# Another prologue and last stage, rows of padding left out of a convolution, one place for normalised rows, and ten places for gathered corners

## The chip, the cores and the metric

The kernel runs on one core of a Trainium2 chip. The metric is the device time of one execution in microseconds: 3787.99 is the median of three runs before the change (3777.88 to 3793.22).

## What is computed

x has 8 images of 256 channels and 56 x 56 pixels, in float32. Two layers are applied, each on the group-normalised input (32 groups) and with the input added to its result:

```python
x = x + _L0_conv_ref(_gn(x), ...)   # offsets and masks from 7x7 depthwise + 1x1, then a 3x3 deformable convolution
x = x + _L1_conv_ref(_gn(x), ...)   # 1x1 over x and its upsampled Haar details, batch norm, relu
```

The first layer computes, for each of nine taps at each pixel, an offset in y and x and a mask; reads the four neighbours of the place it points to; weighs and sums them; and multiplies by a 256 x 256 weight for each tap. Pixels outside of the image count as nought, in the 7 x 7 convolution (padding 3) too. The second layer's batch norm runs over all images, so that nothing can be stored as a result before the last y is known.

## The kernel before

The work goes through 56 stages (G), seven to an image (NG), each of eight rows of pixels (448, GP). Stage s has nine taps k, and for each of them three or four tiles of 128 pixels, 32 to a stage.

**Gathers.** GpSimd issues one indirect DMA for each tile (L372): 128 rows of 4 KB, the four corners with 256 channels, into one of nine places (SLOTS) in `slots`. It waits until VectorE has combined the tile that had the place (`combined`). ScalarE multiplies the first corner (L814), VectorE adds the other three (L554) into one of eight places of `comb`; TensorE transposes the tile (L996), ScalarE copies it out and scales it (L829), and TensorE multiplies by the tap's weights (L1007).

**Offsets.** Window f (eight rows with three above and below) is convolved with the 7 x 7 kernels and the 1 x 1 together: `z_rows(f, ky)` (L962 to L977) issues 12 matmuls of 480 columns (L972) for each kernel row ky. Weights and inputs are each split in a high and a low half of float32r. Window s + 2 is convolved during stage s, a kernel row at a tap. The rows of x for it come to `raw`, which has two places; ScalarE normalises them in place (L766), moves the window on by eight rows and copies the high half (L770 to L789), and VectorE subtracts to have the low half (`split`, L465 to L476). Rows of padding are kept at nought by L779, L788, L471 and L473, and are convolved like the others. From z, the convolved rows, TensorE makes offsets and masks for each pixel (`offsets`, L982), and VectorE the indices and weights (`cells`, `weights`).

**The shift.** Since the gathers read x before it is normalised, the normalisation's shift is added apart: for the next image in its fifth and sixth stage (s % 7 of 4 and 5). VectorE waits for TensorE in `mask_shift` (L450) and again, behind ScalarE's L876, in `split_shift` (L456).

**Second layer.** Seven stages behind, TensorE makes the details at half resolution (`half_rows`, L1033, 32 matmuls of 112 columns) and the 1 x 1 of x (`second_layer`, L1043) into one bank, `y_ps`; VectorE upsamples and adds into `ybuf`, which has one place for each half of the channels (L582 to L605). SP stores it (L290). Seven such steps are left when the last stage ends.

**The end.** The result is made in 32 units of 128 channels and half an image: SP loads y and x1 of a unit (L321, L322), ScalarE normalises y (L934), VectorE adds (L747), SP stores (L343). There is room for seven units; four are loaded ahead of the last seven steps of y, three when the last y is stored, and the others as places come free.

**The prologue.** SP issues x's first image (for its statistics), 15 small loads, then rows of x and weights (L237 to L301). VectorE makes the statistics, then the products of the 7 x 7 and 1 x 1 weights (L622), rounds them and has the low half (L632, L634). TensorE convolves window 0, sums the taps of w_def (L1065, 36 matmuls), and makes the offsets of stage 0. VectorE combines the second layer's weights (L657 to L666) before it computes the first cells. Window 1 follows, then stage 0.

The order of each engine's instructions is written out by hand, and each engine takes its own in that order: an instruction that waits holds up all behind it. The loads and stores of SP go out in order too.

```python
for s in range(G):
    if s + LAG + 1 < G:
        load_raw(s + LAG + 1)
```

## Time and profile before

| | us |
|---|---|
| median of three runs | 3787.99 |
| the profiled execution | 3781.84 |
| its span, first to last instruction | 3780.0 |
| TensorE (PE) busy | 3474.4 |
| VectorE (DVE) busy | 3003.3 |
| GpSimd (POOL) busy | 2237.4 |
| ScalarE (ACT) busy | 1917.8 |

The span has three parts: up to 93.69 us the prologue; up to 3527.9 the stages; and then the last y and the result, in which TensorE stops at 3603. Shares of the span mix these parts. PE is TensorE's matmuls, PEld its weight loads, SPq the queue of SyncE (SP). A row of a timeline ends with the time for which the engine was idle before it and with what it waited for.

### The profile page before, as it was taken

What the parts mean: (1) busy time and instruction counts of PE and PEld (TensorE: products, weight loads), DVE (VectorE), ACT (ScalarE), POOL (GpSimd) and SP (SyncE); (2) the same over time, 40 slices, a digit from 0 to 9 for tenths busy, and PEclk for the clock granted to TensorE, in tenths of its full rate; (3) what the DMA queues carried; (4) which work ended last, traced back from release to release, by engine and by line L of the source; (5) the groups of instructions that cost most, each with busy time, mean ns of one, the idle gap of its engine ahead of it and who ended that gap; (6) DMA issues with size and microseconds to landing.
All of it is one profiled execution on the core that took longest, in us unless ns stands there. A gap on an engine that the chain in (4) does not pass through costs nothing.

```text
span 3780.0 us, 48254 instructions
## 1 busy us (share of the span) xinstructions
PE 3474.4 (92%) x15668; PEld 2443.7 (65%) x15668; DVE 3003.3 (79%) x7900; ACT 1917.8 (51%) x4220; POOL 2237.4 (59%) x1806
## 2 busy tenths in 40 slices
PE   5999999999999999999999999999999999997800
PEld 4666667767767677767777667766776667774500
DVE  4888778888887888888888788888888788878542
ACT  1555555545455555554555455555555454544332
POOL 2667666666666666656566666666666566667100
PEclk9999999999999999999999999999999999999955
DMA  5798888979898888888888888888989798888489
GB/s 184 270 341 303 309 309 299 323 275 327 298 325 294 307 305 311 301 298 291 320 307 312 277 313 315 297 293 307 340 281 325 255 315 297 309 279 299 172 346 414
DMA packets 348907, 1137.96 MB, mean 301 GB/s; under 512 B 36976, under 2 KB 108272, under 8 KB 348528
## 3 DMA queue, kind: packets, MB, share of 16 engines
q0 software_dynamic: 254464, 924.96, 69.8%
q1 hardware_dynamic: 94192, 209.91, 14.6%
q8 instruction: 126, 2.06, 0.2%
q14 instruction: 125, 1.02, 0.1%
HBM read 1057.65 MB, written 77.07 MB: 300 GB/s over the span
## 4 chain that ended last, share of the span: by engine, by line
PE 77%; DMA 8%; DVE 8%; POOL 4%; issue 2%; ACT 1%; SPq 0%; DVEq 0%; ACTq 0%
PE bank L1007 33%; PE bank L972 23%; PE bank L996 9%; PE bank L1033 5%; DVE comb L554 4%; PE bank L1043 4%; POOL slots L372 4%; DMA slots<-in_table,idx 4%; DMA result<-slots 1%; DMA result<-x1r 1%; PE bank L982 1%; DMA result<-comb 1%; DMA result<-upad 1%; PE bank L1023 1%; DMA result<-w_def 1%
## 5 line engine op out<-in xcount | busy, mean ns | idle before, releaser
L372 POOL DMA_INDIRECT slots<-in_table,idx x1792 | 2229.0, 1244 | 1272.2 <-DVE comb L554 796.7
L554 DVE SCALAR_TENSOR_TENSOR comb<-slots,wts,comb 128x256 f32<-128x256 f32 (+1 forms) x5376 | 2176.1, 477 | 252.8 <-ACT comb L814 243.3
L1007 PE MATMUL bank<-samp,w_def 128*128 128x448 f32 x4032 | 1610.8, 543 | 0.0
L1007 PEld LDWEIGHTS bank<-samp,w_def 128*128 128x128 f32 x4032 | 757.5, 192 | 587.5 <-issue 569.6
L814 ACT ACTIVATE comb<-slots,wts 128x256 f32<-128x256 f32 (+1 forms) x1792 | 812.6, 510 | 454.7 <-DMA slots<-in_table,idx 452.7
L829 ACT ACTIVATE samp<-bank,nrm_n 128x448 f32<-128x448 f32 (+1 forms) x1008 | 584.0, 608 | 872.5 <-PE bank L996 869.8
L972 PE MATMUL bank<-win_h,w_zh 128*128 128x480 f32 x1568 | 643.8, 411 | 11.8 <-DVE slots L637 6.2
L972 PE MATMUL bank<-win_h,w_zl 128*128 128x480 f32 x1568 | 598.6, 382 | 0.0
L972 PE MATMUL bank<-win_l,w_zh 128*128 128x480 f32 x1568 | 596.7, 381 | 0.0
L996 PE MATMUL bank<-ident,comb 128*128 128x128 f32 x3584 | 486.6, 277 | 60.1 <-DVE comb L554 37.5
L996 PEld LDWEIGHTS bank<-ident,comb 128*128 128x128 f32 x3584 | 414.3, 142 | 193.5 <-issue 120.0
L972 PEld LDWEIGHTS bank<-win_h,w_zh 128*128 128x128 f32 x1568 | 297.3, 190 | 58.3 <-issue 10.0
L972 PEld LDWEIGHTS bank<-win_l,w_zh 128*128 128x128 f32 x1568 | 297.5, 190 | 47.3 <-issue 10.0
L972 PEld LDWEIGHTS bank<-win_h,w_zl 128*128 128x128 f32 x1568 | 296.3, 189 | 46.6
L1033 PEld LDWEIGHTS bank<-x1r,w_l 128*128 128x128 f32 x1792 | 209.5, 192 | 11.3 <-issue 7.9
L1033 PE MATMUL bank<-x1r,w_l 128*128 128x112 f32 x1792 | 209.4, 273 | 2.2 <-ACT x1r L840 2.2
L1043 PE MATMUL bank<-x1r,w_l 128*128 128x448 f32 x448 | 191.9, 551 | 12.7 <-DVE ybuf L602 12.7
L589 DVE SCALAR_TENSOR_TENSOR vert<-upad 128x120 f32<-128x120 f32 x224 | 53.1, 277 | 178.7 <-ACTq L864 156.1
L851 ACT COPY upad<-bank 128x112 f32<-128x112 f32 x112 | 22.9, 257 | 264.4 <-PE bank L1033 264.4
L1043 PEld LDWEIGHTS bank<-x1r,w_l 128*128 128x128 f32 x448 | 83.9, 192 | 93.6 <-issue 73.7
L831 ACT ACTIVATE samp<-bank,nrm_n 128x64 f32<-128x64 f32 x448 | 140.5, 314 | 0.0
L572 DVE SCALAR_TENSOR_TENSOR x1r<-bank,bias_s,xres 128x448 f32<-128x448 f32 x112 | 71.5, 680 | 77.8 <-PE bank L1007 77.5
(131 smaller groups left out, 1697.0 us busy)
## 6 DMA issues: line engine op xcount, KB each, us to landing
slots<-in_table,idx POOLq DMA_INDIRECT x1792, 6.5
xres<-in_x SPq DMA_DIRECT2D x56, 448.0 KB, 7.8
x_d<-x1r SPq DMA_DIRECT2D x56, 448.0 KB, 10.7
y_d<-ybuf SPq DMA_DIRECT2D x112, 224.0 KB, 6.5
ahead<-in_x SPq DMA_DIRECT2D x49, 448.0 KB, 5.0
raw<-in_x SPq DMA_DIRECT2D x40, 448.0 KB, 9.2
slots<-y_d SPq DMA_DIRECT2D x15, 784.0 KB, 7.5
slots<-x_d SPq DMA_DIRECT2D x10, 784.0 KB, 9.1
```

Source lines behind the costliest of these rows:

```text
L372: pool.indirect_dma_start(slots[0:rows, t % SLOTS, :, :].rearrange("p a c -> p (a c)"), None, table.rearrange("e a c -> e (a c)"), bass.In ...
L554: ins = v.scalar_tensor_tensor(comb[0:rows, t % COMBS, :], slots[0:rows, t % SLOTS, corner, :], wts[0:rows, s % RING, corner // 2, corner ...
L572: v.scalar_tensor_tensor(x1r[:, s % X1S, m, :], out_ps[(2 * s + m) % 3][:, 0:GP], bias_s[:, m:m + 1], xres[:, m, :], ALU.add, ALU.add).the ...
L589: last = v.scalar_tensor_tensor(o[:, :, odd, :], u[:, j * UR + 1:j * UR + 1 + UR, :], 3.0, u[:, j * UR + 2 * odd:j * UR + 2 * odd + UR, :] ...
L814: a.mul(comb[0:rows, t % COMBS, :], slots[0:rows, t % SLOTS, 0, :], wts[0:rows, s % RING, 0, 0, col:col + 1]).then_inc(product, 1)
L829: last = a.mul(samp[:, n % 3, c, 0:width], samp_ps[c][:, 0:width], scale)
L831: last = a.mul(samp[:, (n + 1) % 3, c, FULL * P:GP], samp_ps[c][:, GP:512], scale)
L972: ins = t.matmul(z_ps[:, 0:ZW], w[:, c, ky, h, :], win[:, c, ky:ky + ROWS, ZS * h:ZS * h + ZX], start=(ky == 0 and h == 0 and c == 0 and i ...
L996: ins = t.transpose(samp_ps[c][:, i * P:(i + 1) * P], comb[:, (s * TILES + place) % COMBS, c * P:(c + 1) * P], ident[:])
L1007: ins = t.matmul(out_ps[(2 * s + m) % 3][:, 0:GP], w_def[:, c, k, m * P:(m + 1) * P], samp[:, n % 3, c, :], start=(k == 0 and c == 0), sto ...
L1033: ins = t.matmul(off_ps[:, UCOL + m * UR * UH:UCOL + (m + 1) * UR * UH], w_l1[:, c, 1 + q, m * P:(m + 1) * P], pix[:, q // 2, q % 2], star ...
L1043: ins = t.matmul(y_ps[:, 0:GP], w_l1[:, c, 0, m * P:(m + 1) * P], x1r[:, h % X1S, c, :], start=(c == 0), stop=(c == CH - 1))
```

## The change

- **Prologue.** Five small loads go out from ScalarE's queue, the others from SP's. VectorE makes the products of the weights before the statistics; ScalarE does the rounding, in two halves. TensorE sums the taps ahead of window 0; the offsets of stage 0 follow window 0, window 1 comes behind them. VectorE combines the second layer's weights while window 0 is convolved. ScalarE prepares window 2 within stage 0 instead of before it.
- **Padding.** `z_rows` leaves out the rows of padding: in an image's first window the kernel rows 0, 1 and 2 have 5, 6 and 7 rows to convolve, in its last the rows 4, 5 and 6 have 7, 6 and 5. In the first window the kernel row 3 comes first, since that one writes all rows. The instructions that kept padding at nought go.
- **raw** has one place: a load waits until VectorE has split the window before.
- **SLOTS** is 10.
- **Last stage.** y alternates between `ahead` and `ybuf`, and between two banks; six units are loaded from ScalarE's queue when the last tile is combined, two by SP when the last tap is done, three behind the last y.

The diff, cut (names of semaphores and the places of counters left out):

```diff
@@ -38 +38 @@
-SLOTS = 9
+SLOTS = 10
@@ -54 +54 @@
-PARTS = 7
+EARLY, MIDDLE, PARTS = 6, 8, 11
@@ -109 +109 @@
-        raw = sb("raw", [P, 2, CH, FIRST_ROWS, W])
+        raw = sb("raw", [P, CH, FIRST_ROWS, W])
@@ -213 +214 @@
         def tail_unit(n):
...
-            piece = [slots_flat[:, i * QP:(i + 1) * QP] for i in range(5)]
-            piece += [w_def_flat[:, 0:QP], w_def_flat[:, QP:2 * QP], comb_flat[:, 0:QP], samp_flat[:, 0:QP]]
-            piece += [x1r_flat[:, i * QP:(i + 1) * QP] for i in range(4)] + [upad_flat[:, 0:QP]]
-            return piece[2 * (n % PARTS)], piece[2 * (n % PARTS) + 1]
+            of_y = [slots_flat[:, i * QP:(i + 1) * QP] for i in range(6)]
+            of_x1 = [w[:].bitcast(F32).rearrange("p c k h n -> p (c k h n)")[:, i * QP:(i + 1) * QP]
+                     for w in (w_zh, w_zl) for i in range(2)]
+            of_x1 += [win[:].bitcast(F32).rearrange("p m h w -> p (m h w)")[:, 0:QP] for win in (win_h, win_l)]
+            of_y += [w_def_flat[:, 0:QP], comb_flat[:, 0:QP]]
+            of_x1 += [w_def_flat[:, QP:2 * QP], samp_flat[:, 0:QP]]
+            of_y += [x1r_flat[:, i * QP:(i + 1) * QP] for i in (0, 2)] + [upad_flat[:, 0:QP]]
+            of_x1 += [x1r_flat[:, i * QP:(i + 1) * QP] for i in (1, 3)] + [w_l1[:].rearrange("p m a o -> p (m a o)")[:, 0:QP]]
+            return of_y[n % PARTS], of_x1[n % PARTS]
+        def y_is_late(h):
+            return h >= G - NG and (h - G + NG) % 2 == 0
+        def y_place(h):
+            return ahead if y_is_late(h) else ybuf
+        def y_bank(h, m):
+            return z_ps if h >= G - NG and m == 1 else y_ps
@@ -238 +254 @@
-                (dw_tmp, dw),
-                (pw_s[:], pw),
-                (dwb_s[:], dwb),
-                (pwb_tmp, pwb[None, :].broadcast_to((P, NO))),
+                (onehot, onehot_in),
+                (first_c[:], first_in),
+                (mask[:], mask_in),
+                (sel[:], sel_in),
...
-                (gavg[:], gavg_in),
-                (sel[:], sel_in),
...
-                (first_c[:], first_in),
-                (mask[:], mask_in),
-                (onehot, onehot_in),
...
-                sp.dma_start(dst, src).then_inc(consts_loaded, 16)
+                sp.dma_start(dst, src).then_inc(tables_loaded, 16)
...
             def load_raw(f):
...
-                if f >= 2:
-                    sp.wait_ge(split_done, f - 1)
...
+                if f >= 1:
+                    sp.wait_ge(split_done, f)
@@ -287 +298 @@
-                    sp.dma_start(y_v[b, :, m, j * GP:(j + 1) * GP], ybuf[:, m, :]).then_inc(y_stored[m], 16)
+                    sp.dma_start(y_v[b, :, m, j * GP:(j + 1) * GP], y_place(h)[:, m, :])\
+                        .then_inc((y_late if y_is_late(h) else y_stored)[m], 16)
+            def load_unit(n):
+                b, m, cols = tail_place(n)
+                to_y, to_x1 = tail_unit(n)
+                sp.dma_start(to_y, y_v[b, :, m, cols]).then_inc(in_y[n % PARTS], 16)
+                sp.dma_start(to_x1, x1_v[b, :, m, cols]).then_inc(in_x1[n % PARTS], 16)
...
-            load_raw(1)
...
-            load_raw(2)
...
+            load_raw(1)
+            load_raw(2)
@@ -315 +333 @@
-            def load_unit(n):
-                b, m, cols = tail_place(n)
-                to_y, to_x1 = tail_unit(n)
-                sp.dma_start(to_y, y_v[b, :, m, cols]).then_inc(in_y[n % PARTS], 16)
-                sp.dma_start(to_x1, x1_v[b, :, m, cols]).then_inc(in_x1[n % PARTS], 16)
-            sp.wait_ge(x1_ready, 2 * G)
-            sp.wait_ge(combined, TILES * G)
...
-            for m in range(CH):
-                sp.wait_ge(y_stored[m], 16 * (G - NG))
-            for i in range(2):
-                sp.wait_ge(x1_stored[i], 16 * (G // 2))
-            for n in range(4):
+            for n in range(EARLY, MIDDLE):
...
-                sp.wait_ge(y_stored[m], 16 * G)
+                sp.wait_ge(y_stored[m], 16 * (G - NG + NG // 2))
+                sp.wait_ge(y_late[m], 16 * (NG - NG // 2))
+            for i in range(2):
+                sp.wait_ge(x1_stored[i], 16 * (G // 2))
...
-            for n in range(4, PARTS):
+            for n in range(MIDDLE, PARTS):
@@ -349 +358 @@
         @block.gpsimd
         def _(pool):
...
-            nc.gpsimd.memset(dwb_wide.rearrange("p f c n -> p (f c n)"), 0.0)
+            nc.gpsimd.memset(dwb_wide.rearrange("p f c n -> p (f c n)"), 0.0).then_inc(cleared, 1)
...
+            for wide in (v_main, t_wide):
+                nc.gpsimd.memset(wide[:].rearrange("p a k -> p (a k)"), 0.0)
...
-            for wide in (v_main, t_wide):
-                nc.gpsimd.memset(wide[:].rearrange("p a k -> p (a k)"), 0.0)
@@ -467 +476 @@
-                if f % NG == 0:
-                    v.memset(win_l[:, :, 0:PAD, :].bitcast(F32), 0.0)
-                elif f % NG == NG - 1:
-                    v.memset(win_l[:, :, KEPT + rows:WR, :].bitcast(F32), 0.0)
@@ -597 +602 @@
-                if h >= 1:
+                if y_is_late(h):
+                    if h > G - NG:
+                        dve.wait_ge(y_late[m], 16 * ((h - G + NG) // 2))
+                elif h > G - NG:
+                    dve.wait_ge(y_stored[m], 16 * (G - NG + (h - G + NG) // 2))
+                elif h >= 1:
...
-                v.tensor_tensor(ybuf[:, m, :], y_ps[:, 0:GP], resized[:].rearrange("p r w -> p (r w)"), ALU.add)\
+                to = y_place(h)[:, m, :]
+                v.tensor_tensor(to, y_bank(h, m)[:, 0:GP], resized[:].rearrange("p r w -> p (r w)"), ALU.add)\
...
-            for m in range(CH):
-                dve.wait_ge(x0_loaded[m], 16)
-                for j in range(NG):
-                    last = v.bn_stats(st_n[:, m, j, :], x1r[:, j, m, :])
-            last.then_inc(setup, 1)
-            dve.wait_ge(setup, 1)
-            n_start(0)
-            dve.wait_ge(consts_loaded, 15 * 16)
...
+            dve.wait_ge(consts_loaded, 5 * 16)
@@ -619 +623 @@
-                if c == 0:
-                    n_var(0)
...
+            for m in range(CH):
+                dve.wait_ge(x0_loaded[m], 16)
+                for j in range(NG):
+                    last = v.bn_stats(st_n[:, m, j, :], x1r[:, j, m, :])
+            last.then_inc(setup, 1)
...
-            n_end(0)
-            v.tensor_copy(w_zh[:], w_z).then_inc(setup, 1)
...
-            v.tensor_tensor(w_zl[:], w_z, w_zh[:].bitcast(F32), ALU.subtract).then_inc(setup, 1)
-            split(0)
+            n_start(0)
+            for c in range(CH):
+                dve.wait_ge(w_rounded, c + 1)
+                last = v.tensor_tensor(w_zl[:, c], w_z[:, c], w_zh[:, c].bitcast(F32), ALU.subtract)
+                if c == 0:
+                    n_var(0)
+            last.then_inc(setup, 1)
...
+            n_end(0)
+            dve.wait_ge(tables_loaded, 10 * 16)
@@ -648 +659 @@
+            split(0)
+            dve.wait_ge(cleared, 2)
...
+            split(1)
...
-            split(1)
...
+            combine(0, 1)
...
-            combine(0, 1)
...
@@ -775 +788 @@
-                    if f >= 1:
-                        a.mul(win_h[:, :, 0:PAD, :], ident_zero(f), 0.0)
@@ -784 +795 @@
-                if j == NG - 1:
-                    a.mul(win_h[:, :, KEPT + rows:WR, :], ident_zero(f), 0.0)
@@ -875 +881 @@
+            for dst, src in (
+                (dw_tmp, dw),
+                (pw_s[:], pw),
+                (dwb_s[:], dwb),
+                (gavg[:], gavg_in),
+                (pwb_tmp, pwb[None, :].broadcast_to((P, NO))),
+            ):
+                act.dma_start(dst, src).then_inc(consts_loaded, 16)
...
+            a.activation(bn[:, 0, 2:3], eps_s[:, 0:1], ACT.Sqrt, bias=eps_s[:, 0:1], scale=1.0)
+            act.wait_ge(setup, 1)
+            for c in range(CH):
+                a.copy(w_zh[:, c], w_z[:, c]).then_inc(w_rounded, 1)
...
-            act.wait_ge(consts_loaded, 15 * 16)
+            act.wait_ge(cleared, 2)
+            act.wait_ge(tables_loaded, 10 * 16)
...
-                a.copy(w_sum[:, i, :], samp_ps[i % 2][:, 0:C]).then_inc(sums_copied, 1)
+                a.copy(w_sum[:, i, :], (samp_ps[0], samp_ps[1], y_ps)[i][:, 0:C]).then_inc(sums_copied, 1)
+            normalise_raw(1)
...
-            normalise_raw(1)
...
-            normalise_raw(2)
-            move_window(2)
@@ -901 +918 @@
+                    if s == 0 and k == 0:
+                        normalise_raw(2)
+                        move_window(2)
@@ -920 +940 @@
+            act.wait_ge(combined, TILES * G)
+            act.wait_ge(split_done, G)
+            act.wait_ge(z_ready, G)
+            images = -(-EARLY // 4)
+            for m in range(CH):
+                act.wait_ge(y_stored[m], 16 * NG * images)
+            for i in range(2):
+                act.wait_ge(x1_stored[i], 16 * NG * images // 2)
+            for n in range(EARLY):
+                b, m, cols = tail_place(n)
+                to_y, to_x1 = tail_unit(n)
+                act.dma_start(to_y, y_v[b, :, m, cols]).then_inc(in_y[n % PARTS], 16)
+                act.dma_start(to_x1, x1_v[b, :, m, cols]).then_inc(in_x1[n % PARTS], 16)
@@ -959 +992 @@
-            def z_rows(f, ky):
-                if ky == 0:
+            def z_rows(f, turn):
+                j = f % NG
+                ky = (PAD, 0, 1, 2, 4, 5, 6)[turn] if j == 0 else turn
+                top = max(PAD - ky, 0) if j == 0 else 0
+                end = min(ROWS + PAD - ky, ROWS) if j == NG - 1 else ROWS
+                if turn == 0:
@@ -969 +1007 @@
-                            ins = t.matmul(z_ps[:, 0:ZW], w[:, c, ky, h, :],
-                                           win[:, c, ky:ky + ROWS, ZS * h:ZS * h + ZX],
-                                           start=(ky == 0 and h == 0 and c == 0 and i == 0),
-                                           stop=(ky == KS - 1 and h == 1 and c == CH - 1 and i == 2))
...
+                            ins = t.matmul(z_ps[:, top * ZX:end * ZX], w[:, c, ky, h, :],
+                                           win[:, c, ky + top:ky + end, ZS * h:ZS * h + ZX],
+                                           start=(turn == 0 and h == 0 and c == 0 and i == 0),
+                                           stop=(turn == KS - 1 and h == 1 and c == CH - 1 and i == 2))
@@ -1036 +1074 @@
             def second_layer(h, m):
-                if 2 * h + m >= 1:
+                if h > G - NG:
+                    pe.wait_ge(y_ready, 2 * h + m - 1)
+                elif h == G - NG and m == 1:
+                    pe.wait_ge(v_copied, G)
+                    pe.wait_ge(v_split, G)
+                elif 2 * h + m >= 1:
...
-                    ins = t.matmul(y_ps[:, 0:GP], w_l1[:, c, 0, m * P:(m + 1) * P], x1r[:, h % X1S, c, :],
+                    ins = t.matmul(y_bank(h, m)[:, 0:GP], w_l1[:, c, 0, m * P:(m + 1) * P], x1r[:, h % X1S, c, :],
...
-            pe.wait_ge(consts_loaded, 15 * 16)
-            stat(nrm_n[:, 0], n_chain, 3, STAT_N, n_mm)
...
+            pe.wait_ge(consts_loaded, 5 * 16)
...
-            for ky in range(KS):
-                z_rows(0, ky)
+            stat(nrm_n[:, 0], n_chain, 3, STAT_N, n_mm)
...
+            pe.wait_ge(tables_loaded, 10 * 16)
...
-                if i == 2:
-                    pe.wait_ge(sums_copied, 1)
...
-            pe.wait_ge(t_masked, 1)
-            offsets(0)
+            for turn in range(KS):
+                z_rows(0, turn)
...
-            for ky in range(KS):
-                z_rows(1, ky)
+            offsets(0)
+            for turn in range(KS):
+                z_rows(1, turn)
```

## Rows read from the trace of the kernel before

**Rows 1.** The page, parts 1 and 5: TensorE's busy time, the gathers.

```profile
PE 3474.4 (92%) x15668; PEld 2443.7 (65%) x15668; DVE 3003.3 (79%) x7900; ACT 1917.8 (51%) x4220; POOL 2237.4 (59%) x1806
...
L372 POOL DMA_INDIRECT slots<-in_table,idx x1792 | 2229.0, 1244 | 1272.2 <-DVE comb L554 796.7
```

**Rows 2.** Busy time by stretch: stages 2 to 6, 16, 19, 26, 54, then the end.

```profile
core 0: us, PE busy (x) PEld busy (x) DVE busy (x) ACT busy (x) POOL busy (x), PEclk, DMA share, GB/s
...
209.08:505.93 296.85, 280.22 (x1198) 192.65 (x1197) 239.53 (x637) 158.08 (x343) 200.35 (x161) 0.98 0.87 312
...
1061.92:1122.63 60.71, 60.71 (x279) 42.93 (x278) 51.49 (x137) 33.10 (x74) 39.24 (x33) 1.00 0.90 314
...
1245.09:1311.02 65.93, 62.54 (x283) 43.81 (x284) 57.13 (x149) 37.53 (x82) 48.13 (x38) 1.00 0.91 323
1676.55:1745.82 69.27, 64.32 (x285) 44.96 (x285) 57.25 (x149) 37.48 (x82) 47.20 (x38) 0.98 0.87 306
...
3419.22:3473.40 54.18, 45.28 (x193) 28.02 (x194) 47.31 (x128) 27.57 (x65) 41.27 (x30) 0.97 0.87 317
...
3527.90:3605.70 77.80, 56.55 (x292) 38.49 (x290) 43.98 (x110) 14.45 (x45) 0.00 (x0) 0.93 0.36 136
3605.70:3780.00 174.30, 0.00 (x0) 0.00 (x0) 59.48 (x38) 53.81 (x33) 0.00 (x0) 0.50 0.99 405
```

**Rows 3.** Timeline at the end of stage 18 and in 19: start, length, engine, line.

```profile
1232.61 1.33 POOL L372 DMA_INDIRECT slots<-in_table,idx  x1 [9.96 <-DVE comb L554]
...
1242.42 0.51 ACT L814 ACTIVATE comb<-slots,wts 128x256 f32<-128x256 f32 x1 [4.41 <-DMA slots<-in_table,idx]
...
1259.12 1.46 PE L959 MATMUL bank<-w_sum,t_wide 128*73 128x256 f32 x6
...
1268.31 0.87 PE L996 MATMUL bank<-ident,comb 128*128 128x128 f32 x6 [1.24 <-DVE comb L554]
```

**Rows 4.** Timeline of the prologue, TensorE and GpSimd.

```profile
31.00 0.74 PE L972 MATMUL bank<-win_h,w_zh 128*128 128x480 f32 x1 [6.17 <-DVE slots L637]
...
52.11 7.93 PE L1065 MATMUL bank<-w_def,slots 128*128 128x256 f32 x36
...
69.06 1.09 POOL L372 DMA_INDIRECT slots<-in_table,idx  x1 [60.12 <-DVE idx L504]
...
71.39 0.77 PE L972 MATMUL bank<-win_h,w_zh 128*128 128x480 f32 x1 [5.65 <-DVE win_l L474]
...
93.69 0.52 PE L1016 MATMUL bank<-ident,v_main 128*73 128x128 f32 x3 [2.31 <-ACT z_s L800]
```

**Rows 5.** DMA issues of the whole span: count, KB each, median us to landing.

```profile
raw<-in_x SPq DMA_DIRECT2D x40, 448.0 KB, 9.2
...
w_def<-in_wdef SPq DMA_DIRECT2D x1, 2304.0 KB, 11.7
...
slots<-in_dw SPq DMA_DIRECT2D x1, 98.0 KB, 10.1
```

**Rows 6.** The chain of waits in stage 18, and a group of weight loads.

```profile
1184.82 3.01 PE bank L1007 x8
...
1195.93 2.61 PE bank L972 x12
...
1222.81 3.58 PE bank L1033 x32
...
L972 PEld LDWEIGHTS bank<-win_h,w_zh 128*128 128x128 f32 x1568 | 297.3, 190 | 58.3 <-issue 10.0
```

**Rows 7.** Timeline after the last stage: y of the last image, early loads.

```profile
3532.97 0.30 ACT L755 ACTIVATE nrm_m<-nrm_m,eps_s 128x2 f32<-128x2 f32 x1 [9.73 <-DVE nrm_m L433]
...
3544.69 0.49 SPq L322 DMA_DIRECT2D w_def<-x_d  x1
...
3561.05 0.62 DVE L602 TENSOR_TENSOR ybuf<-bank,resized 128x448 f32<-128x448 f32 x1 [3.58 <-DMA y_d<-ybuf]
...
3585.01 1.68 PE L1043 MATMUL bank<-x1r,w_l 128*128 128x448 f32 x4
...
3592.93 1.68 PE L1043 MATMUL bank<-x1r,w_l 128*128 128x448 f32 x4
```

More of the change, by code:

```diff
@@ L171, in build @@
         sums_copied = sem("sums_copied")
-        raw_loaded = [sem(f"raw_loaded{i}") for i in range(2)]
+        raw_loaded = sem("raw_loaded")
         ahead_loaded, ahead_read = sem("ahead_loaded"), sem("ahead_read")
@@ L192, in build @@
         y_stored = [sem(f"y_stored{m}") for m in range(CH)]
+        y_late = [sem(f"y_late{m}") for m in range(CH)]
         bn_chain, bn_std, bn_ready = sem("bn_chain"), sem("bn_std"), sem("bn_ready")
@@ L763, in normalise_raw @@
                     act.wait_ge(n_ready, 2 * b + 2)
-                act.wait_ge(raw_loaded[f % 2], 16 * (f // 2 + 1))
+                act.wait_ge(raw_loaded, 16 * (f + 1))
                 for m in range(CH):
-                    last = a.activation(raw[:, f % 2, m, 0:rows, :], raw[:, f % 2, m, 0:rows, :], ACT.Identity,
+                    last = a.activation(raw[:, m, 0:rows, :], raw[:, m, 0:rows, :], ACT.Identity,
                                         bias=q[:, 5, m:m + 1], scale=q[:, 4, m:m + 1])
```

48 lines of the change are left out of this document (22 added, 26 removed).

## The prediction

> **What bounds the kernel now.** I read the page first: TensorE is busy 92% of the span, and the gathers on GpSimd 1.24 us each, 1792 of them [rows 1]. A share over stages of different kinds doesn't say what a microsecond of matmul is worth, so I cut the span into stages, each from one cover transposition (L1016) to the next, and had the busy time of each [rows 2]. Number them 0 to 55, seven to an image, counted from nought:
>
> - Most stages from 8 to 52 take 60.71 us and TensorE is busy in all of it. Here a matmul less is time less, and a faster gather is worth nothing.
> - The sixth stage of an image waits: stage 19 takes 65.93 with 62.54 busy, stage 26 takes 69.27 with 64.32 busy, of which 1.8 is the clock, at 0.98 (full is 2.4 GHz; the other level is 1.2). Six stages (12, 19, 26, 33, 40, 47) are like these, 3.4 to 6.8 above 62.5: about 5.1 each, 31 together.
> - Stages 2 to 6, which have no second layer yet, take 296.85 with 280.22 busy; stage 54, which has no window left to convolve, takes 54.18 with 45.28 busy. These follow the gathers.
> - Then come 77.8 us in which the last image's y is made with DMA at 0.36, and 174.3 us in which DMA is at 0.99 and moves 405 GB/s: the normalised result, 32 units of two loads and a store.
>
> Why a sixth stage waits is read from the timeline around the end of stage 18 [rows 3]. GpSimd stops for 9.96 us, because its nine places are full while VectorE is held up in the fifth stage by the shift of the next image; ScalarE then waits 4.41 for a gather; at 1259.12 TensorE issues the shift's matmuls, for which VectorE waits in its turn, and at 1268.31 the transpositions wait for a combined tile.
>
> **Part A, the prologue: -14 us.** Now [rows 4]: window 0 is convolved from 31.00, the sums of w_def's taps follow at 52.11 and take 7.93, the first gather goes out at 69.06, window 1 starts at 71.39 and stage 0 at 93.69. The change puts the tap sums ahead of window 0 and the products of the offset weights ahead of the statistics of x. VectorE's set-up is the same work in another order, less one cast that goes to ScalarE; the products it brings forward take some 6 us, so its statistics end near 23 instead of 17. w_def takes 11.7 us to land [rows 5] and is issued some 4 us sooner, five loads ahead of it having left the queue, so it is there by then. So the 36 sums run from about 23, partly at 1.2 GHz (7.93 to 16 us; I take 11, since window 0 begins cold in the trace too), and window 0 starts at 34, three later than now. Its 84 matmuls take 18.3 - 1.8 = 16.5 (part B) and end at 50.5. From the end of the sums (60.0) to the first gather it takes 9 us in the trace: the copies of z, the offsets and the cell arithmetic, and VectorE's second-layer weights, which hold the cells up by some 2.5. These weights move into the time of window 0 and cost nothing there (their 2.5, if window 0 were too short for them); 6.5 remain, and the first gather goes out at 57, 12 us sooner. Window 1 starts at 57 instead of 71.39 and takes the same 20, and copies 2: stage 0 starts near 78 to 79, 15 sooner. Inside stage 0 ScalarE's preparation of window 2 moves from before the first sample copy to behind it; both orders stall TensorE once, and I take 1 us against the change. Bounds: -6, where the constants land late, to -18.
>
> The five small loads that start VectorE's chain move to ScalarE's queue. On SP's the first took 10.1 us to land, issued behind 3.1 MB of x, and so landed near 12 [rows 5]; no load of this trace runs on ScalarE's queue. Between 12 and next to nothing after the issue (4) I take 8, the middle; 12 makes the chain 4 us later and part A -10. The Trainium skill speaks against the move: its first page, "Trainium Kernel Development and Optimization", section Key Constraints, says that DMAs from SP, ACT and POOL run on the same 16 engines and that several issuers save only issue time. By that alone the sum has the later end; the trace can't decide, as it has no such load.
>
> **Part B, rows not convolved: -15 us.** Window 0 of an image skips 3, 2 and 1 rows in three of the seven kernel rows, window 6 likewise: 6 rows of 60 columns in 12 matmuls each, 4,320 columns a window. Twelve matmuls of 480 columns take 2.61 us [rows 6], 217 ns each, which is 480 columns at 2.4 GHz (200 ns) and 17 over; so a window saves 1.8 us. Window 0 of the first image is in part A; the other 15 lie in fifth and sixth stages: 27 us. Not all of it arrives. In the sixth stage the wait at 1268.31 hangs on the shift's matmuls 9 us before; the skip of three rows lies between them (0.9), and one of 0.9 to 1.5 lies between the fifth stage's hold-up and the wait after it. A shorter TensorE waits longer there. I take 2.1 of 3.6 lost in half the cases, and all 5.4 in stages 4, 5 and 53, which follow the gathers: 15 left. Bounds: -9 to -27. The zeroing that goes (0.5 us on ScalarE, 0.4 on VectorE, once a window) is hidden under TensorE and counts nothing, except in the sixth stage, within C.
>
> **Part C, a tenth place: -25 us.** With one place more GpSimd issues one gather during each hold-up, so each tile behind it comes one turn earlier, 1.24 us [rows 1], and more where a gather drags. Applied to the waits: of the six sixth stages' 31 us I take 13 (2.2 each), of the 22 us that stages 2 to 6 lie above TensorE at full clock 8, of stages 54 and 55 two each. Bounds: nothing, if the gathers are held by DMA (share 0.87 in these stages) and not by places; -57, if those 31 and 22 go whole with the four.
>
> **Part D, the last stage: -27 us.** Two waits go from making y [rows 7]. The steps now come every 7.92 us (3585.01 to 3592.93), of which the 32 narrow matmuls are 3.58 and the eight wide ones 3.01 (as eight of the same 448 columns take) [rows 6]; the rest is TensorE waiting for VectorE to empty its one bank. With a second bank the step is 6.6: 1.3 by five steps. One step also waits for a store of y that stands behind the early loads in SP's queue (3561.05, idle 3.58, a step 5.8 longer); the second place for y takes that away. Together 12. The last four y, which VectorE alone paces, stay. Then eight units lie in SBUF instead of four: 4 x 1.606 MB less to move at 405 to 424 GB/s, 15 to 16 us. ScalarE issues 12 loads before the last statistics; at the 0.49 that SP takes for such a load that is 6 us, in a stretch of 9.73 in which ScalarE is idle [rows 7]. Without that cover it costs up to 6. Bounds: -18 to -31.
>
> **Part E, one place for normalised rows: 0.** SP's load of the next window now waits for VectorE's split at the end of a stage instead of being free at once. SP sat until then anyway (it stores y first), behind it stand a load and stores that wait for later work, and the rows are needed three quarters of a stage on, some 45 us; the load takes 9.2 [rows 5].
>
> **Sum.** -14 - 15 - 25 - 27 = -81, against the profiled execution's own 3781.84 (span 3780.0): 3701. The median of the runs shown is 3787.99, 6 above that execution; I leave the forecast at 3701 and widen the range by 4.
>
> **Rivals.**
> - *The chain takes it back.* If the waits of the sixth stages are timed by the shift and not by places, B and C come to nothing, and longer waits lower the clock in the boundaries that keep it now (1.8 each for two): 3781.84 - 41 + 4 = 3745. For it: TensorE's wait at 1268.31 behind its own matmuls. Against: the 9.96 us stop. "TensorE: Matmul & The Clock Gate", Part 1, of the Trainium skill says that the throttled state is the default and activity lifts it; stage 26 agrees (0.98). Chance 0.15.
> - *Places were the whole matter.* All waits go, and the skip arrives in full: 3782 - 41 - 27 - 57 = 3657. For: the stop. Against: DMA at 0.87 to 0.91. Chance 0.12.
> - *Shorter matmuls don't end sooner*, as weight loads of 190 ns [rows 6] set the pace: a window saves 0.9, so B is halved, 3709. Against: of 112 columns, 32 come in 3.58 us, 112 ns each, with a load for each. Chance 0.05.
> - *The early loads collide* with the stores of x1 and y on the same engines and y is made no faster: D is -13, 3715. Chance 0.10.
> - *Slower: the one place for normalised rows.* If the load lands after ScalarE's turn, ScalarE, and TensorE behind it, are held in some 52 stages. To pass 3801 it takes 100 / 52 = 1.9 us of lateness a stage; at 2 us the time is 3805. Against: 45 us of slack against 9.2. Chance 0.02.
>
> **How the numbers follow.** The forecast has 0.54, and 0.02 is left for several parts that fall short together, within 0.5% of no change (19 us, about what a measurement of this kernel can tell from none). All other cases but the slower one are faster by more: 0.96 faster, 0.02 same, 0.02 slower. The range runs from the second rival to the first, with the 4: 3653 to 3749.
>
> **What would show it.** Right: the first gather near 57 and stage 0 near 79; ordinary stages still 60.71; sixth stages near 63; steps of y at 6.6 without a wait on a store; eight units ready when the batch statistics are, and about 159 us from there to the end. Wrong: sixth stages unchanged (C), matmuls of 300 columns at 190 ns (B), a raw wait on ScalarE (E), the products of the offset weights beginning later than 12 us (A).

## The result, and the profile after

The changed kernel takes 3744.75 us (median; 3742.41 to 3747.66), the kernel before 3782.93 in the same comparison: a ratio of 0.9897, 95% interval 0.9874 to 0.9919. So the change is worth 38 us, where 81 were forecast. The time lies inside the range and beside the first rival's 3745.

The profiled execution has a span of 3745.8. With both traces cut into stages as in the prediction, the 34 us between the two spans come from these stretches:

| stretch | before | after | difference | forecast |
|---|---|---|---|---|
| start to stage 1 | 154.9 | 140.1 | -14.8 | -14 |
| stages 1 to 8 | 475.3 | 480.3 | +5 | -8 in stages 2 to 6 (C) and up to -3.6 in 4 and 5 (B) |
| six pairs of a fifth and a sixth stage | 778.4 | 777.2 | -1.2 | -13 (C) and some 10 of B's 15 |
| the other stages from 9 to 52 | 1944.7 | 1946.1 | +1.4 | 0 |
| stage 53 to the last tap | 175.2 | 175.9 | +0.7 | -4 (C) and -1.8 (B) |
| last tap to the end | 251.5 | 226.1 | -25.4 | -27 |

The last tap ends with its last matmul, at 3528.44 before and 3519.63 after. The ends arrived, and the middle did not. Busy time by stretch of the changed kernel, in the order of [rows 2] with stage 18 put in: stages 2 to 6, 16, 18, 19, 26, 54, then the end (columns as there).

```profile
199.11:494.41 295.30, 280.45 (x1197) 193.94 (x1198) 239.18 (x635) 155.85 (x341) 206.05 (x160) 0.97 0.87 312
1054.73:1115.48 60.75, 60.75 (x278) 42.92 (x277) 51.41 (x137) 32.62 (x74) 41.01 (x33) 1.00 0.89 315
1176.23:1236.52 60.29, 59.68 (x284) 42.70 (x283) 48.15 (x138) 30.99 (x71) 34.79 (x26) 1.00 0.78 268
1236.52:1305.38 68.86, 63.69 (x284) 44.93 (x283) 57.26 (x149) 34.48 (x77) 47.62 (x40) 0.95 0.89 318
1669.79:1739.11 69.32, 63.66 (x284) 44.94 (x283) 57.22 (x149) 34.59 (x77) 47.82 (x40) 0.95 0.88 313
3407.38:3465.14 57.76, 48.18 (x194) 30.56 (x195) 50.47 (x137) 29.89 (x69) 44.86 (x34) 0.89 0.87 323
3519.63:3590.00 70.37, 54.75 (x291) 39.52 (x290) 46.41 (x114) 14.74 (x46) 0.00 (x0) 0.89 0.57 225
3590.00:3745.80 155.80, 0.00 (x0) 0.00 (x0) 56.69 (x34) 53.09 (x32) 0.00 (x0) 0.50 1.00 410
```

An ordinary stage is unchanged, as forecast. Stage 26 lasts 69.32, 69.27 before, although its window has three kernel rows cut. Stage 19 got 2.9 longer, and TensorE idles 5.2 us in it where it idled 3.4; its clock was 1.00 there before and is 0.95 now. Where that comes from is read in the timeline from the end of stage 18, the stretch of [rows 3]: VectorE, GpSimd, then TensorE.

```profile
1219.66 0.48 DVE L594 SCALAR_TENSOR_TENSOR vert<-upad 128x120 f32<-128x120 f32 x2 [8.07 <-ACTq L870]
...
1222.10 3.63 DVE L559 SCALAR_TENSOR_TENSOR comb<-slots,wts,comb 128x256 f32<-128x256 f32 x9
...
1239.09 1.43 DVE L479 TENSOR_TENSOR win_l<-raw,win_h 128x1232 fp32r<-128x1232 f32 x1
...
1254.85 0.42 DVE L465 TENSOR_TENSOR w_shift<-bank,w_shift 9x256 fp32r<-9x256 f32 x1 [2.85 <-ACT w_shift L882]
...
1258.34 3.65 DVE L559 SCALAR_TENSOR_TENSOR comb<-slots,wts,comb 128x256 f32<-128x256 f32 x9
```

```profile
1225.21 1.33 POOL L381 DMA_INDIRECT slots<-in_table,idx  x1 [11.50 <-DVE comb L559]
1226.85 1.15 POOL L381 DMA_INDIRECT slots<-in_table,idx  x1 [0.31 <-issue]
1228.30 4.05 POOL L381 DMA_INDIRECT slots<-in_table,idx  x1 [0.30 <-issue]
1232.65 5.29 POOL L381 DMA_INDIRECT slots<-in_table,idx  x1 [0.30 <-issue]
```

```profile
1244.92 0.88 PE L1034 MATMUL bank<-ident,comb 128*128 128x128 f32 x6 [3.07 <-DVE comb L559]
...
1252.95 1.46 PE L992 MATMUL bank<-w_sum,t_wide 128*73 128x256 f32 x6
...
1255.27 0.30 PE L1010 MATMUL bank<-win_l,w_zh 128*128 128x300 f32 x1
1255.41 0.30 PE L1010 MATMUL bank<-win_h,w_zl 128*128 128x300 f32 x1
...
1262.05 0.88 PE L1034 MATMUL bank<-ident,comb 128*128 128x128 f32 x6 [2.10 <-DVE comb L559]
...
1264.24 0.50 PE L1010 MATMUL bank<-win_h,w_zh 128*128 128x360 f32 x1
1264.54 0.50 PE L1010 MATMUL bank<-win_l,w_zh 128*128 128x360 f32 x1
```

VectorE has two waits in this stretch. At 1219.66 it has stood 8.07 us at the second layer's step for the half rows (`second_layer(s - NG - 1, 0)`, behind tap 6), which TensorE makes a tap later in a fifth stage than in others. No tile is combined meanwhile, so no place comes free, and GpSimd stops: 11.50 us now, 9.96 in [rows 3]. Afterwards VectorE is busy until 1245 with one gap of 0.71, and TensorE idles 3.07 for a combined tile. At 1254.85 VectorE waits again, 2.85 us, for the shift (1.71 before), and seven microseconds later TensorE idles 2.10 for the tile behind that; this was 1.24 [rows 3]. The tenth place let GpSimd run a turn further ahead and stand longer (the first run below parts this from the rest), and the shorter TensorE waits for the same two steps of VectorE. After these waits the clock falls to the lower of its levels: the matmuls of 360 columns at 1264.24 and 1264.54 begin 0.30 us apart, which is 360 columns at 1.2 GHz.

Both waits stood in the kernel before as well. Their VectorE rows, which the prediction's rows don't have:

```profile
1227.05 0.48 DVE L589 SCALAR_TENSOR_TENSOR vert<-upad 128x120 f32<-128x120 f32 x2 [7.67 <-ACTq L864]
...
1261.15 0.42 DVE L456 TENSOR_TENSOR w_shift<-bank,w_shift 9x256 fp32r<-9x256 f32 x1 [1.71 <-ACT w_shift L876]
```

The prologue after, beside [rows 4]: the tap sums, the first gather, window 1, stage 0.

```profile
25.25 10.82 PE L1104 MATMUL bank<-w_def,slots 128*128 128x256 f32 x36
...
59.15 1.13 POOL L381 DMA_INDIRECT slots<-in_table,idx  x1 [50.21 <-DVE idx L509]
59.26 0.77 PE L1010 MATMUL bank<-win_h,w_zh 128*128 128x480 f32 x1 [3.09 <-DVE win_l L479]
...
82.75 0.52 PE L1054 MATMUL bank<-ident,v_main 128*73 128x128 f32 x3 [2.31 <-ACT z_s L806]
```

The end after, beside [rows 7]: steps of y, and the statistics of the batch.

```profile
3544.53 3.73 PE L1071 MATMUL bank<-x1r,w_l 128*128 128x112 f32 x32
...
3551.11 3.73 PE L1071 MATMUL bank<-x1r,w_l 128*128 128x112 f32 x32
...
3557.69 3.73 PE L1071 MATMUL bank<-x1r,w_l 128*128 128x112 f32 x32
...
3589.50 0.17 DVE L749 RECIPROCAL bn<-bn 128x2 f32<-128x2 f32 x1 [0.36 <-ACT bn L962]
```

A step of y takes 6.58 and none waits for a store. From this reciprocal to the end it is 156.3; before, the reciprocal stands at 3608.00, 172.0 from the end.

### The profile page after: what moved, and what is told of

It is laid out like the page before. It is cut to its first block, busy times and chain, and to the rows that moved or that the text cites. A ratio compares the mean times of both kernels' runs of the same rounds, so it can differ in the third digit from the quotient of the medians.

```text
span 3745.8 us, 48223 instructions
## 1 busy us (share of the span) xinstructions
PE 3462.0 (92%) x15668; PEld 2443.3 (65%) x15668; DVE 2993.7 (80%) x7884; ACT 1896.1 (51%) x4208; POOL 2298.4 (61%) x1806
## 4 chain that ended last, share of the span: by engine, by line
PE 74%; DVE 8%; DMA 8%; POOL 6%; issue 3%; ACT 2%; SPq 0%; ACTq 0%; DVEq 0%
PE bank L1045 32%; PE bank L1010 22%; PE bank L1034 8%; POOL slots L381 6%; PE bank L1071 5%; DVE comb L559 4%; DMA slots<-in_table,idx 4%; PE bank L1086 4%; DMA result<-slots 2%; PE bank L1020 1%; DMA result<-x1r 1%; PE bank L1061 0%; ACT z_s L806 0%; DVE st_m L583 0%; PE bank L1054 0%
## 5 line engine op out<-in xcount | busy, mean ns | idle before, releaser
L381 POOL DMA_INDIRECT slots<-in_table,idx x1792 | 2290.1, 1278 | 1202.8 <-DVE comb L559 742.8
L820 ACT ACTIVATE comb<-slots,wts 128x256 f32<-128x256 f32 (+1 forms) x1792 | 789.8, 511 | 235.9 <-DMA slots<-in_table,idx 235.1
L1010 PE MATMUL bank<-win_h,w_zh 128*128 128x480 f32 (+3 forms) x1568 | 637.4, 406 | 6.7 <-DVE v_s L471 3.6
L1010 PE MATMUL bank<-win_l,w_zh 128*128 128x480 f32 (+3 forms) x1568 | 592.2, 378 | 0.0
L1010 PE MATMUL bank<-win_h,w_zl 128*128 128x480 f32 (+3 forms) x1568 | 589.2, 376 | 0.0
L577 DVE SCALAR_TENSOR_TENSOR x1r<-bank,bias_s,xres 128x448 f32<-128x448 f32 x112 | 71.5, 679 | 80.0 <-PE bank L1045 79.6
```

What stands on the lines that cost most here:

```text
L381: pool.indirect_dma_start(slots[0:rows, t % SLOTS, :, :].rearrange("p a c -> p (a c)"), None, table.rearrange("e a c -> e (a c)"), bass.In ...
L577: v.scalar_tensor_tensor(x1r[:, s % X1S, m, :], out_ps[(2 * s + m) % 3][:, 0:GP], bias_s[:, m:m + 1], xres[:, m, :], ALU.add, ALU.add).the ...
L820: a.mul(comb[0:rows, t % COMBS, :], slots[0:rows, t % SLOTS, 0, :], wts[0:rows, s % RING, 0, 0, col:col + 1]).then_inc(product, 1)
L1010: ins = t.matmul(z_ps[:, top * ZX:end * ZX], w[:, c, ky, h, :], win[:, c, ky + top:ky + end, ZS * h:ZS * h + ZX], start=(turn == 0 and h = ...
```

## The experiments

Every run was timed beside the kernel before, whose median lay between 3782.9 and 3786.8 us each time. Executions of one kernel in one series lie up to 17 us apart, so a few microseconds between two medians, or between two traces, tell nothing by themselves.

**Undo a part in the changed kernel.** Nine places:

```diff
-SLOTS = 10
+SLOTS = 9
...
```

> The changed kernel with its ring of gathered corners back at nine places (the tail's own use of the tenth place is kept, so the memory stays). Theory: at the boundary of two samples the work is set by VectorE, which waits 8.07 us for the half rows and then has no idle time for 25 us; a tenth place only lengthens GpSimd's stop (9.96 to 11.50 us). Then nine places give the same time as the changed kernel, 3745 within 4 us, and stages 18 and 19 stay at about 129 us together. Rival, as part C of the prediction had it: places set the sixth stages, and the tenth is worth up to 25 us, hidden by another loss; then this run is 10 to 25 us slower than the changed kernel, 3755 to 3770.

Measured: 3744.0 (ratio to the kernel before 0.9884, 0.9867 to 0.9900): no difference that the runs can tell. GpSimd's stop at the same place is 10.33 us, VectorE's wait 8.04:

```profile
1219.13 0.48 DVE L594 SCALAR_TENSOR_TENSOR vert<-upad 128x120 f32<-128x120 f32 x2 [8.04 <-ACTq L870]
```

```profile
1224.68 1.33 POOL L381 DMA_INDIRECT slots<-in_table,idx  x1 [10.33 <-DVE comb L559]
```

So 1.2 us of the stop of 11.50 come from the tenth place, and VectorE's wait is the same with and without it. Stages 18 and 19 take 127.2 together, 129.2 with ten places. The tenth place is worth nothing that shows in this kernel, and part C's 25 us fall.

Padding rows convolved and zeroed again:

```diff
-                ky = (PAD, 0, 1, 2, 4, 5, 6)[turn] if j == 0 else turn
-                top = max(PAD - ky, 0) if j == 0 else 0
-                end = min(ROWS + PAD - ky, ROWS) if j == NG - 1 else ROWS
+                ky, top, end = turn, 0, ROWS
...
```

> The changed kernel with all 49 taps of the convolution taken over all rows again, padding rows included, in the old order of ky, and the padding rows zeroed for each sample by ScalarE and VectorE, as before. Theory: most of what the skip saves is given back where the next wait ends at VectorE; only window 0's 1.8 us and about 1.2 of the 3.6 us of each of the seven boundaries come through, so this run is 5 to 10 us slower than the changed kernel (about 3752), and less if TensorE's clock stays higher in stages 25, 32 and 39. Rival, as part B had it: the skip arrives in half the cases or in full, and this run is 15 to 29 us slower, 3760 to 3774.

Measured: 3741.15 (0.9881, 0.9866 to 0.9897): no slower, so even the 5 to 10 us of the theory are not there in the whole. By the traces it is 1.8 longer up to stage 1 and 1.2 in the six pairs (778.4), and 11 shorter in stages 1 to 8, of which the edit touches two (4 and 5). Stages 18, 19 and 26 of this run:

```profile
1168.68:1230.26 61.58, 61.58 (x285) 43.59 (x284) 49.35 (x142) 31.41 (x72) 34.42 (x25) 1.00 0.75 265
1230.26:1297.88 67.62, 64.02 (x284) 44.70 (x283) 56.70 (x147) 34.47 (x77) 46.71 (x40) 0.97 0.89 321
...
1663.55:1731.26 67.71, 64.01 (x284) 44.71 (x283) 56.65 (x147) 34.48 (x77) 47.07 (x40) 0.97 0.89 318
```

With 1.9 us more of matmuls in stage 18 TensorE doesn't idle there; in 19 it idles 3.6 instead of 5.2, and the clock is 0.97 instead of 0.95. The two stages take 129.20, with the skip 129.15: there the skip is given back whole.

**Move a wait of VectorE.** The second layer's step in fifth stages, one tap later:

```diff
-                    if s >= NG + 1 and k == 6:
+                    if s >= NG + 1 and k == (7 if s % NG == 4 else 6):
                         second_layer(s - NG - 1, 0)
```

> The changed kernel with VectorE's step of the second layer that waits for the half rows moved from behind tap 6 to behind tap 7, in every fifth stage of a sample alone. Theory: VectorE stood 8.07 us at it, since the half rows come a tap later in that stage; moved, it doesn't wait, GpSimd's stop of 11.50 us shrinks below 4, and the two stalls of TensorE at the head of the sixth stage (0.61 and about 3.3 us) go, in six boundaries, with a clock nearer to 1.0: 4 to 7 us each, 3705 to 3722. Rival: the stalls are timed by the gathers after the stop, or by the chain of the shift, not by this wait; then the time is 3740 to 3748 and the stalls stand.

Measured: 3690.65 (0.9743, 0.9727 to 0.9758), 54 us below the changed kernel, more than the theory had. VectorE's wait and GpSimd's stop before stage 19:

```profile
1211.58 0.48 DVE L594 SCALAR_TENSOR_TENSOR vert<-upad 128x120 f32<-128x120 f32 x2 [4.51 <-ACTq L870]
```

```profile
1217.39 3.31 POOL L381 DMA_INDIRECT slots<-in_table,idx  x1 [4.53 <-DVE comb L559]
1221.01 5.29 POOL L381 DMA_INDIRECT slots<-in_table,idx  x1 [0.30 <-issue]
```

The wait is halved and not gone as expected, but the first stall of TensorE is gone; one of about 2.3 is left in a sixth stage. The gathers of 3 to 5 us stand there still, so they did not make that stall. The six pairs take 740 us instead of 777; of the rest 8 come from stages 53 and 54 (121.3 to 113.3 together) and 5 from stages 1 to 8. These 5 are not the edit's, since up to stage 10 both kernels have the same instructions; that much two executions differ there. The stages of the edit and those right behind them give 45.

The split of the shift, behind the statistics and the next cells:

```diff
-                        if s % NG == 5 and s // NG + 1 < B:
-                            split_shift(s // NG + 1)
                         if s >= 1:
                             x1_statistics(s - 1)
...
                     if k == 2 and s + 1 < G:
                         cells(s + 1)
+                    if k == 2 and s % NG == 5 and s // NG + 1 < B:
+                        split_shift(s // NG + 1)
```

> The changed kernel with VectorE's split of the shift, for which it waits 2.85 us in every sixth stage of a sample, moved behind the statistics of x1 and the cells of the next stage, after the same tap. Theory: the wait is filled with work, and TensorE's stall of 2.10 us two taps later shrinks to below 0.5: 1 to 3 us in each of six boundaries, 3728 to 3740. Rival: the shifted weights are then late instead, and TensorE waits for the tail tiles or the next sample's cells: 3745 to 3760.

Measured: 3713.57 (0.9812, 0.9798 to 0.9826), 31 us below, more than the theory had. By the traces 23 of it lie in the six pairs (753.9) and 11 in stages 1 to 8, of which the edit touches stage 5 alone. VectorE waits 1.13 instead of 2.85 for the shift, and the stall of 2.10 is gone; the one at the head of the stage, now 3.26, stands, as it should.

```profile
1239.66 0.42 DVE L465 TENSOR_TENSOR w_shift<-bank,w_shift 9x256 fp32r<-9x256 f32 x1 [1.13 <-ACT w_shift L882]
```

```profile
1229.01 1.54 PE L1034 MATMUL bank<-ident,comb 128*128 128x128 f32 x6 [3.26 <-DVE comb L559]
```

**Both moves, and the parts again on top of them.**

> The changed kernel with both of VectorE's steps moved, the second layer's in the fifth stage to behind tap 7 and the split of the shift behind the statistics and cells. Moved alone they gave 54 and 31 us. Theory: with the first one moved, a stall of 2.28 us is left at the ninth tap of each of six sixth stages, and the clock at 0.95 to 0.97 in three of them; the second move takes these away: 6 times 2.3 and some 8 us of clock below 3691, so 3665 to 3680. Rival: the two gains are the same time counted twice, since both end in one VectorE queue; then 3685 to 3695.

Measured: 3674.43 (0.9707, 0.9690 to 0.9724), as the theory had it. Stages 18, 19 and 26:

```profile
1156.99:1216.52 59.53, 59.53 (x284) 42.63 (x283) 50.82 (x145) 31.67 (x73) 38.07 (x28) 1.00 0.84 286
1216.52:1278.77 62.25, 60.51 (x285) 42.73 (x283) 54.75 (x142) 33.62 (x75) 44.17 (x37) 1.00 0.92 335
...
1642.39:1703.10 60.71, 60.35 (x285) 42.82 (x284) 54.64 (x142) 34.06 (x75) 46.76 (x37) 1.00 0.92 334
```

Stage 26 does the same work as in the changed kernel in 60.71 instead of 69.32: 5.3 less idle time, and 63.66 - 60.35 = 3.3 us less of matmuls, which is the clock.

> The kernel with both steps moved and nine gathered places in place of ten. Theory: GpSimd's stop at the boundary is short once VectorE doesn't wait, so the places don't bind there, and this run stands within 5 us of the one with ten. Rival, part C of the prediction behind a cover: the places bind as soon as VectorE's waits are gone, and nine cost 13 us or more.

Measured: 3686.11 (0.9741, 0.9721 to 0.9760). The tenth place is now worth 11.7 us, between the two expectations. The traces are 7.7 apart, 6 of it in stages 1 to 7 (415 to 409) and 3 in the six pairs (728 to 724). The 6 are little more than the 5 by which two executions of the same instructions differ there; but in all traces together stages 1 to 7 take 414.6 to 420.5 with nine places (four runs) and 402.6 to 418.0 with ten (nine runs), so some gain there is likely, and its size is open.

> The kernel with both steps moved and the padding rows convolved and zeroed again. Theory: the skip was lost to VectorE's waits alone; with these gone TensorE sets the boundary, and the rows cost what they take: 3.6 us in six boundaries, and 1.8 for window 0, so 15 to 25 us slower than with the skip. Rival: the skipped time is given back wherever it is taken, since the shift's chain or the gathers set the sixth stage: within 6 us.

Measured: 3700.17 (0.9779, 0.9760 to 0.9798). The skip is now worth 25.7 us. Stages 18, 19 and 26 with the padding rows and both moves:

```profile
1164.98:1226.44 61.46, 61.46 (x284) 43.51 (x283) 52.65 (x147) 32.31 (x74) 39.82 (x29) 1.00 0.83 284
1226.44:1288.49 62.05, 62.05 (x285) 43.79 (x284) 53.40 (x141) 33.61 (x75) 45.21 (x37) 1.00 0.92 332
...
1654.03:1716.08 62.05, 62.05 (x285) 43.79 (x283) 53.03 (x141) 33.77 (x75) 44.19 (x37) 1.00 0.93 327
```

TensorE never idles in them, as in an ordinary stage, so here a matmul less is time less until it has to wait again: the six pairs take 741.0, and 724.3 without the padding rows. That is 16.7 of the 21.6 us of matmuls left out there, since then TensorE idles 0.1 to 1.7 in a sixth stage.

**The kernel before, with both moves.** The same two edits in the kernel before, nothing else.

> The kernel before, with the same two steps of VectorE moved and nothing else changed. Theory: in it the waits of 7.67 and 2.85 us stood too, but in the shadow of longer matmuls and of the missing place, so moving them is worth less than the 80 us or so that it is in the changed kernel: 3735 to 3760, and the change, measured between the two moved kernels, is worth 70 to 90 us, as the prediction had it. Rival: the waits cost both kernels the same, and this run is 75 to 85 us below the kernel before, 3700 to 3712, the change being worth 38 us with and without them.

Measured: 3740.36 (0.9877, 0.9858 to 0.9896), 44 us below the kernel before; the changed kernel gains 70 from the same edits. Between the two moved kernels the change is worth 65.9 us, a little under the 70 to 90 expected and well above the rival's 38. Its stages 18, 19 and 26, with nine places:

```profile
1181.68:1243.11 61.43, 61.43 (x285) 43.57 (x284) 52.67 (x147) 32.22 (x73) 42.05 (x28) 1.00 0.80 280
1243.11:1305.11 62.00, 62.00 (x284) 43.85 (x283) 53.48 (x141) 34.02 (x76) 42.32 (x37) 1.00 0.92 334
...
1670.49:1732.50 62.01, 62.01 (x285) 43.84 (x283) 52.96 (x140) 34.12 (x76) 44.60 (x37) 1.00 0.92 330
```

The waits that the prediction put down to places go away here without a place being added.

**Two tries at the early stages.** ScalarE's move of the window rows, behind the last tap's sample copy:

```diff
                     copy_samples(s, k)
+                    if k == 8 and s + LAG + 1 < G:
+                        move_window(s + LAG + 1)
...
                         copy_z(s + LAG)
-                        if s + LAG + 1 < G:
-                            move_window(s + LAG + 1)
```

> The kernel with both of VectorE's steps moved, and ScalarE's move of the window rows (2.6 us) put from ahead of the copy of the last tap's samples to behind it. Theory: in stages 1 to 7 TensorE waits 0.6 to 2.6 us for that copy three microseconds into a stage, because the move stands ahead of it; moved, the stall goes (some 1.5 to 2.5 us in each of seven stages) and the clock doesn't dip: 10 to 18 us below 3674, 3656 to 3664. Rival: the late thing is the copy of z that stands ahead of both, behind the gathers; the stall goes to the window's split instead and the time stays within 4 us.

Measured: 3692.51, 18 us slower than without the move: a miss for both expectations. In stages 1 to 7 it gains little (406.6, 409.2 without it), while from stage 9 on most stages pay, ordinary ones 0.5 to 1.2 each: VectorE's split of the window, which had no wait there, now waits for ScalarE, with the combining of the next tile behind it. The row of stage 20, and stage 9 of this run:

```profile
1280.05 1.09 DVE L479 TENSOR_TENSOR win_l<-raw,win_h 128x896 fp32r<-128x896 f32 x1 [2.68 <-ACT win_h L798]
```

```profile
608.05:669.27 61.22, 61.10 (x279) 42.77 (x277) 51.51 (x136) 32.31 (x75) 39.70 (x32) 1.00 0.87 305
```

SP's order, on top of both moves:

```diff
-                for n, _ in ahead_in(s):
-                    if n + 1 < len(AHEAD):
-                        load_ahead(n + 1)
                 if s >= 1:
                     load_residual(s)
                     store_x1(s - 1)
+                for n, _ in ahead_in(s):
+                    if n + 1 < len(AHEAD):
+                        load_ahead(n + 1)
```

> The kernel with both of VectorE's steps moved and SP's order within a stage changed: the residual's load and the store of x1 ahead of the early load of the next sample's rows. Theory: the slow gathers of 4 to 5.6 us stand where these three transfers go out together, but the order of three issues within a microsecond doesn't part them, so it is worth nothing: 3670 to 3680. Rival: the transfers are spread, gathers keep to about 1 us, and stages 1 to 7 get 5 to 15 us shorter.

Measured: 3669.08 (0.9700, 0.9685 to 0.9714), the fastest of all, but its interval overlaps that of the two moves alone; whether the order on SP is worth its 5 us stays open. The next run, with both tries, speaks against it.

> Both of VectorE's steps moved, the move of the window rows behind the copy of the last tap's samples, and SP's residual load and x1 store ahead of the early load. If the order on SP is worth nothing, this equals the run with the moved window rows alone, within 5 us; if it spreads the transfers, it is the fastest of all by 5 us or more.

Measured: 3694.56, within 5 us of the moved rows alone (3692.51): the first case, in which the order on SP is worth nothing.

## Why the prediction came out as it did

**Where it failed: part C, and B's "half the cases".** The step that failed stands in the reading of [rows 3]: "GpSimd stops for 9.96 us, because its nine places are full while VectorE is held up in the fifth stage by the shift of the next image". The places were full, but for another reason. VectorE was held up 7.67 us at the second layer's step, behind the half rows, as its row shows and as moving that step shows (-54 by the medians, -45 by the traces in the fifth and sixth stages). A place more doesn't end such a hold-up; it only moves the point at which GpSimd stops. The 13 us taken from the sixth stages were therefore 0: nine places cost the changed kernel nothing, and in the kernel before the waits of these stages vanish with nine places once VectorE's two steps are moved.

VectorE works its queue strictly in order, so everything behind such a step waits too. The Trainium skill says so of this engine in "TensorE: Matmul & The Clock Gate", in the table at its head (strict first in, first out). The trace agrees: the tiles of 1222.10 stood behind the row of 1219.66.

Part B's step was "I take 2.1 of 3.6 lost in half the cases". Nearly all of it was lost: the six pairs take 777.2 with the skip and 778.4 without it; in five of them the two lie within 0.7 of each other, and the first is 2.1 shorter with it. Stage 26 shows how. At the full clock its matmuls take 2.1 us less than before: 64.32 - 1.8 = 62.5 [rows 2] against 60.35, measured where the clock stayed at 1.00. Against that its idle time grew by 0.7 (4.95 to 5.66) and the lower clock costs 3.3 instead of 1.8. -2.1 + 0.7 + 1.5 is nothing. The prediction had the longer wait; what it didn't count in B is the clock, 0.95 here for 0.98. That the throttled state is the default and activity lifts it ("TensorE: Matmul & The Clock Gate", Part 1, of the Trainium skill) agrees with these stages at 0.95, in which TensorE waits.

Without the two waits both parts have a size: B 25.7 (27 counted before the loss, and 1.8 in part A), C 11.7 (25 forecast, 13 of it in the six pairs, where the traces have 3). So the arithmetic of the matmuls was right, and the waits that covered it were not read.

**The first rival** gave 3745, and its outcome came true: B and C to nothing, the clock lower in the boundaries. Its cause, the shift alone, is the smaller part of what was measured: moving the split of the shift gives 31 us, moving the second layer's step 54 (23 and 37 in the six pairs). That its time agrees to a microsecond is luck: the six pairs, where its 4 us for the clock belong, got 1.2 shorter, and the 5 in stages 1 to 8 and the 1.4 in the other stages are not in it.

**Stages 1 to 8** got 5 us longer by the two traces and not 8 shorter. Whether the change did that is open: the run with the second layer's step moved has the same instructions up to stage 10 and takes 475.7 there, the kernel before 475.3. Nine places don't explain the 5 either, as the early stages of that run are no shorter (481.6). The changed kernel has 11 gathers of over 3 us in stages 1 to 6 and the kernel before 5, with GpSimd 206.05 us busy in stages 2 to 6 against 200.35 [rows 2]; but the run with SP's order changed has 10 and the shortest early stages of all (463.3). No run here singled out what makes these gathers, and it stays open.

**Part A** was right in sum by luck, -14.8 at stage 1 against -14, since two of its terms missed in opposite ways. The tap sums begin at 25.25 (23 forecast) and take 10.82 (11); the first gather goes out at 59.15 (57), and stage 0 begins at 82.75 (78 to 79), 10.9 sooner than before where 15 was forecast. What is missing there comes back inside stage 0, which is 3.9 shorter where 1 longer was taken. The products of the offset weights begin at 10.84, when the last of the loads on ScalarE's queue has landed, between the 8 taken and the 12 taken as the late bound, and nearer to the second. The rule of the Trainium skill that several issuers save only issue time ("Trainium Kernel Development and Optimization", section Key Constraints) gave that late end. The sum of the part doesn't test it, because of stage 0; for one load by itself, dw, which landed 2.1 us after its issue instead of 10.1, the trace doesn't agree with the rule.

**Part D**: from the last tap to the batch statistics 69.9 us instead of 79.6, so 9.7 of the 12; four units less to move, 15.7 (15 to 16). A step of y takes 6.58 as forecast (6.6).

**Part E and the other rivals.** Ordinary stages are 60.75 against 60.71, and from stage 0 on ScalarE shows no wait for a load of rows, so the one place for normalised rows costs nothing there; in the prologue ScalarE waits 0.90 us for such a load once. Matmuls of 300 columns begin 0.14 us apart, below the 0.19 of a weight load, so shorter matmuls do end sooner here.

## What to carry to other kernels

When an engine stops because its buffers are full, ask which instruction of the consumer is late, and look at what stands in front of it in the consumer's queue; here a deeper ring made the stop longer (10.33 to 11.50 us) and nothing sooner. Before a microsecond of matmul is priced, find the last waiting instruction behind it: where a step of another engine is timed by something else, the saving becomes a longer wait, and here a lower clock with it. Undoing a part on a kernel from which the waits that cover it have been taken (here by two edits of VectorE's order) shows what it is worth; undoing it in the covered kernel showed 0. And look at where the terms of a sum came out before calling it right: part A's sum agreed by two misses.

## What was not expected of the hardware

A sixth stage in which TensorE waited 5.2 to 5.7 us cost it another 3.3 by its clock (63.66 against 60.35 us of the same matmuls), some six tenths of the wait again. With 3.6 to 3.7 of waiting the clock was 0.97 (padding rows back), and with 2.3 it was 0.97 in one sixth stage and 1.00 in another of the same run (19 and 26, second layer's step moved). The length of the waits alone doesn't tell the clock: in the kernel before, stage 12 waits 3.7 us at 1.00 and stage 47 waits 2.8 at 0.95.

The five loads issued on ScalarE's queue at the start landed in 2.1 us (dw) to 7.5 (the offset bias) while 3.1 MB of x were on their way; on SP's queue the same five had taken 7.5 to 10.1, dw the longest [rows 5].

```profile
slots<-in_dw ACTq DMA_DIRECT2D x1, 98.0 KB, 2.1
...
slots<-in_pwb ACTq DMA_DIRECT2D x1, 13.5 KB, 7.5
```

And one tap's difference in the place of one wait was worth some 50 us (54 by the medians, 45 by the traces), more than the whole change.
